# Transformer-conv layers: ACT builds the one-hot of the sums one group ahead

**Profile.** How to read it: one execution, slowest core, us unless ns; L and a number is a source line. 1 busy time by engine, 2 the same in 40 slices (tenths; PEclk the granted TensorE clock), 3 DMA queues, 4 the chain that set the end, 5 groups by cost and what they waited for, 6 DMA issues and landing times. The chain is left out here.

```text
span 3661.3 us, 36088 instructions
## 1 busy us (share of the span) xinstructions
PE 1765.9 (48%) x9551; PEld 1462.5 (40%) x9552; DVE 1845.3 (50%) x4358; ACT 1313.9 (36%) x2392; POOL 2151.2 (59%) x2250
## 2 busy tenths in 40 slices
PE   2335555211772656565333333534566564456564
PEld 1334444111672444444233333334455443355463
DVE  7563223689676576666211111424555562445546
ACT  1003333110231666664100000135676552466665
POOL 0577777100560477777477777177777606777770
PEclk8555555555886887877556565756777786687777
DMA  1645545100452422222111111344444304444440
GB/s 46 151 126 135 127 126 128 32 0 0 138 150 70 130 53 53 53 53 53 50 53 52 53 53 52 59 135 127 127 130 125 100 21 144 124 131 124 127 120 18
DMA packets 220818, 325.04 MB, mean 89 GB/s; under 512 B 39468, under 2 KB 146213, under 8 KB 220655
## 3 DMA queue, kind: packets, MB, share of 16 engines
q0 software_dynamic: 80192, 192.68, 20.1%
q1 hardware_dynamic: 132975, 116.72, 11.1%
q10 hardware_dynamic: 7488, 13.63, 1.2%
HBM read 271.66 MB, written 52.02 MB: 88 GB/s over the span
## 5 line engine op out<-in xcount | busy, mean ns | idle before, releaser
L1520 POOL DMA_INDIRECT A<-tab,i x832 | 816.8, 982 | 444.7 <-issue 252.8
L1311 POOL DMA_INDIRECT A<-tab,A x832 | 790.9, 951 | 411.2 <-issue 253.0
L1344 PE MATMUL ps<-A 128*128 128x128 f32 x1664 | 365.0, 408 | 545.6 <-DMA A<-tab,A 541.3
L1344 PEld LDWEIGHTS ps<-A 128*128 128x128 f32 x1664 | 337.9, 310 | 581.1 <-issue 581.1
L661 POOL DMA_INDIRECT A<-tab,A x416 | 422.2, 1015 | 206.6 <-issue 126.5
L1653 DVE TENSOR_TENSOR A<-A,ps 128x1024 f32<-128x1024 f32 x104 | 127.0, 1221 | 507.0 <-DMA A<-tab,i 498.4
L1608 PE MATMUL ps<-A 128*128 128x132 f32 x1664 | 298.0, 351 | 124.6 <-ACT A L1557 102.4
L1590 PE MATMUL ps<-A 128*128 x1664 | 279.5, 338 | 154.6 <-ACT A L1540 153.9
L1608 PEld LDWEIGHTS ps<-A 128*128 128x128 f32 x1664 | 275.6, 255 | 167.7 <-issue 167.2
L1590 PEld LDWEIGHTS ps<-A 128*128 128x128 f32 x1664 | 267.0, 252 | 166.4 <-issue 164.7
L1366 DVE TENSOR_SCALAR A<-iota_row,A 128x128 f32<-128x128 f32 x416 | 87.6, 298 | 434.9 <-PE ps L1344 421.7
(11 more groups left out here) (370 smaller groups left out, 3492.7 us busy)
## 6 DMA issues: line engine op xcount, KB each, us to landing
spill<-A SPq DMA_DIRECT2D x52, 512.0 KB, 3.4
A<-spill SPq DMA_DIRECT2D x52, 512.0 KB, 4.2
A<-dl_dram SPq DMA_DIRECT2D x104, 256.0 KB, 3.5
A<-tab,A POOLq DMA_INDIRECT x1248, 2.5
A<-dl_dram ACTq DMA_DIRECT2D x52, 256.0 KB, 3.5
A<-tab,i POOLq DMA_INDIRECT x832, 2.8
A<-tab SPq DMA_DIRECT2D x3, 1600.0 KB, 13.0
tab<-A SPq DMA_DIRECT2D x5, 768.0 KB, 8.0
```

The costliest lines, as they stand in the source:

```text
L1311: g.indirect_dma_start(out=rows_b[n % 4][:, k, :], out_offset=None, in_=table, in_offset=bass.IndirectOffsetOnAxis(ap=idx[:, s:s + 1], axis=0)
L1344: last = pe.matmul(psf[:, ds(tiles[k], P)], oh_b[n % 2][:, k * P:(k + 1) * P], rows_b[n % 4][:, k, :], start=False, stop=False, skip_group ...
L1520: g.indirect_dma_start(out=rows_b[n % NROW][:, k, :], out_offset=None, in_=tab3, in_offset=bass.IndirectOffsetOnAxis(ap=i3[:, s:s + 1], ax ...
```

**Starting point.**

| | before |
|---|---|
| median of 3 runs | 3659.82 us (3657.42 to 3662.0) |
| profiled execution, its own time | 3663.14 us |
| its span | 3661.3 us |
| POOL busy | 2151.2 us (59%) |
| DVE busy | 1845.3 us (50%) |
| PE busy | 1765.9 us (48%) |
| ACT busy | 1313.9 us (36%) |

**Computes.**

```python
def _transformer_conv(x, src, dst, Wq, bq, Wk, bk, Wv, bv, Ws, bs):
    q = (x @ Wq + bq).reshape(N, HEADS, CH)
    k = (x @ Wk + bk).reshape(N, HEADS, CH)
    v = (x @ Wv + bv).reshape(N, HEADS, CH)
    alpha = (q[dst] * k[src]).sum(-1) / jnp.sqrt(CH)
    amax = jax.ops.segment_max(alpha, dst, num_segments=N)
    ea = jnp.exp(alpha - amax[dst])
    denom = jax.ops.segment_sum(ea, dst, num_segments=N)
    a = ea / jnp.maximum(denom, 1e-16)[dst]
    out = jax.ops.segment_sum(a[:, :, None] * v[src], dst, num_segments=N)
    return out.reshape(N, HEADS * CH) + x @ Ws + bs
```

**Modification.**

`one_hot_wide` is split in two. `weights_in(m)` copies the weights of group m; `one_hot_wide` keeps the rest, the one-hot alone. In the loop, `one_hot_wide(m + 1)` now stands after `weights_in(m)` and `keep_values`, so the one-hot of a group is built one group earlier than its weights are copied. The one-hot of a chunk's first group comes at the end of the chunk before, ahead of the exponentials. The waits of each part, and the two buffers `oh_b`, are as they were.

```diff
-                    def one_hot_wide(m):
+                    def weights_in(m):
                         if m % GC == 0:
                             a.wait_ge(s_w, m // GC + 1)
                         a.activation(val_b[m % NVAL][:, :, D:VW],
                                      WTc[:, (m % GC) * G * H:(m % GC + 1) * G * H].rearrange("p (k h) -> p k h", k=G),
                                      ACT.Copy).then_inc(s_wc, 1)
+
+                    def one_hot_wide(m):
                         if m:
                             a.wait_ge(s_oh, m)
                         for k in range(G):
...
                         for j in range(GC):
                             if c < NB and c * GC + j + 1 < NG:
                                 one_hot_t(c * GC + j + 1)
+                            m = (c - 1) * GC + j
                             if c:
-                                one_hot_wide((c - 1) * GC + j)
+                                weights_in(m)
                             if c < NB:
                                 keep_values(c * GC + j)
+                            if 0 <= m + 1 < NG:
+                                one_hot_wide(m + 1)
```

**Outcome.** The kernel needs nearly the same time, 0.45% more.

The changed kernel takes 3674.39 us (median of 5 runs, 3668.4 to 3680.7), the kernel before beside it 3658.62 us (3651.58 to 3662.0). The ratio is 1.0045 with a 95% interval of 1.0027 to 1.0063: slower by 0.45%, 16 us, where 2 us less were forecast. The profiled execution took 3677.16 us, its span is 3675.4 us.

What follows compares the result with a forecast made beforehand. POOL was taken to bound the gather stretches, where nothing changes, and ACT the layer ends: 1.1 us less 0.1 us gained per layer, twice, so 2 us off 3659.8, giving 3657.8 us, range 3654 to 3662.

Steps and rivals of the forecast that it cites:

- 2 us less were forecast: Whole kernel: 1.0 us gained at the ends of each layer, twice, so 2 us of 3659.8.
- POOL sets the pace while rows are gathered: Gather stretches of the transformer-conv layers: POOL bounds them with 832 gathers of 982 ns each; ACT has slack.
- no gather waited for a buffer: POOL's idle time of 444.7 us: 252.8 us of issue and 191.9 us in two waits at the layers' starts.
- The mean of 982 ns: Gather stretches: each of POOL's 832 gathers takes 982 ns.
- the 3.7 us by which the transposed one-hot comes later disappear in the four row buffers: Gather stretches: ACT's new order delays the transposed one-hot by 3.7 us, the row buffers absorb it; nothing gained.
- the end of each layer, where the last chunk is summed, gives 1.0 us: Sums of chunk 3's 13 groups, bound by ACT: 1.1 us gained per layer, less 0.1 us for the weights' copy.
- The third Relu waits for PE's first sums: Layer's end: third one-hot's Relu needs the first of two buffers back, starting about 3597.6 instead of 3598.72 us.
- ten Relus 3.66 us apart: Layer's end: ACT's Relus from 3598.72 to 3635.32 us set a 3.66 us pace, which goes on unchanged.
- The strongest way to end slower: Six chunk seams with gathers: late transposed one-hots delay POOL 3.7 us each, 22 us in all, 3682 us; slower: 0.05.
- the range of 3654 to 3662 us: Whole kernel: range around the predicted 3657.8 us, with a chance of 0.88 for within 0.2%.

**Why the prediction was wrong.**

The main cause: with the sums' one-hot behind the copy of the values, ACT builds the transposed one-hot of the next group some 3.5 us later. That operation frees the buffer that the load of a later group's destination indices writes, so this load of 256 KB is now issued 0.5 us ahead of a group's last gather and not 4.0 us. The last gather lands later (the median from a group's last gather to DVE's score product rose from 2.86 to 3.72 us), DVE's weighting starts later, and it now lies over the start of a gather that before came when it was nearly done. Such a gather ends about 0.8 us behind the end of the weighting, in place of 0.946 us behind its own start. POOL, which issues the gathers, sets the pace there, so each hold is lost: the 832 gathers took 833.8 us and not 816.8, 17.0 us more, and the kernel went from 3658.62 to 3674.39 us.

Each link was tried by itself; the kernel before, timed beside these runs, took 3660.26 us. With ACT's changed order kept and only the load moved away from the last gathers (5.9 us later, by one more wait), the kernel took 3656.28 us. With only the load moved beside the last gathers in the kernel before, it took 3683.93 us. With the one-hot a group ahead but in front of the copy of the values, 3655.99 us. With the load beside the last gathers but the weighting cut to an eighth, 3636.21 us, and 2 long gathers in place of 40.

Point by point:

- That POOL sets the pace while rows are gathered, and that no gather waited for a buffer, was right, and after the change POOL's idle time is still 444.3 us, of which 1.5 us are five waits for a buffer. What was missed is that a wait can hide in the duration. The mean of 982 ns was taken as the price of a gather, while the ordinary one took 946 ns and some took up to 1995 ns. The 30 us between them were already holds by DVE (22.0 us on gathers that start under a weighting, 8.1 us under a scan), and they depend on when DVE's operations fall: after the change the weighting's share is 37.8 us.
- That the 3.7 us by which the transposed one-hot comes later disappear in the four row buffers is the step that failed. The delay was looked for in the row buffers only, where it did disappear but for those 1.5 us: in 87 groups DVE's score product waited for the gathers, as before. The other thing that this operation releases, the load of destination indices, was not followed, and it cost the 17.0 us.
- That the end of each layer, where the last chunk is summed, gives 1.0 us was right in mechanism and nearly in size. The third Relu waits for PE's first sums, as said, and it and the ten behind it start 1.1 us (first layer) and 1.2 us (second) sooner behind DVE's first weighting. The whole stretches from the last gather on shrank by 0.6 and 0.8 us. With the calls swapped the Relus move as much, but these stretches changed by +0.6 and -0.8 us, so they vary by about as much as the gain. That kernel took 0.9989 of the time before (0.998 to 0.9999), where 2 us would be 0.9995. The prediction counts ten Relus 3.66 us apart; they are eleven with ten gaps, which changes nothing in its sum.
- The strongest way to end slower was named as ACT holding up the scores at the chunk seams until POOL waits, 22 us in all. The sign and the size were close to what came, but by luck: POOL waited 1.5 us for ACT in all, and the added long gathers stand in the middle of the chunks, at most one in a group, with their starts under DVE's weighting.
- The time lies above the range of 3654 to 3662 us, which allowed for no change in the gathers at all.

That the load delays the landing is shown: it follows the load in both directions, 3.72 to 2.87 us and 2.86 to 3.62 us, and within the kernel before a gather beside a load lands after 3.62 us and not 2.75 us. What happens in the DMA engines in these 0.8 us was not looked into and stays open. The Trainium skill, "DMA: Bandwidth & Descriptors", section "Issuing engines are not separate DMA queues", says that transfers of all issuing engines run on the same 16 DMA engines and interleave; this agrees, as the load is SP's and the gathers are POOL's.

**What to carry to other kernels.**

When an operation is moved on an engine with slack, follow every semaphore that the operations behind it give, the one that releases the next load too, and ask what that transfer and the engine behind it will now run into. What counts is what the transfer falls beside, and not how late it is: 3.5 us later cost 16 us, and 5.9 us later again cost nothing. Where the engine that sets the pace has a mean duration above its median, the difference can be a wait in disguise, and its size depends on the phase of the others. Here the same idea in the other order, the one-hot ahead but in front of the copy of the values, cost nothing.

**What the runs showed of the hardware.**

An indirect gather issued by GpSimd and a DVE operation with both tensor inputs in SBUF are not independent. A gather of 0.946 us that starts while the fp32 multiply (1.22 us) has over 0.35 us to run ends 0.80 to 0.83 us after it, up to 2.0 us in all (74 of 75 such gathers in the two traces); behind a scan it is 0.74 to 0.77 us. A gather that was running when the multiply began was not lengthened (114 of them, 0.95 us at most), and neither was the multiply (1.21 to 1.27 us for all). A multiply of the same shape with one input in PSUM held none. By the timelines, gathers that start under the weighting take 22.0 us over 946 ns in the kernel before and 37.8 us in the changed one, and 0.4 us with the weighting cut to an eighth; that kernel took 0.993 of the time before (0.9913 to 0.9946), with the load still beside the last gathers.

A load of 256 KB on another queue delayed the gathers issued beside it by 0.9 us: in the kernel before, 54 gathers started within 0.25 us of such a load's issue and landed after 3.62 us in the median, and 333 that were 2.5 us or more away from one landed after 2.75 us. Where it is a group's last gather, the group's score product started 0.8 us later (2.86 against 3.6 to 3.7 us behind it, medians).
